# First attention: band tables in a PSUM bank of their own, and another order on ScalarE and PE

**Trace summary.** One profiled execution on the slowest core, in us unless ns is written; L12 is line 12 of the kernel. 1 busy time (PEld: TensorE's weight loads), 2 busy tenths in 40 slices (PEclk: granted clock), 3 DMA queues, 4 the chain that ended last, 5 costly groups with the idle time before them and its releaser, 6 DMA issues. The chain is left out here.

```text
span 3222.3 us, 65079 instructions
## 1 busy us (share of the span) xinstructions
PE 2513.0 (78%) x22782; PEld 1621.4 (50%) x22782; DVE 2109.0 (65%) x3613; ACT 1545.9 (48%) x2590; POOL 890.2 (28%) x1319
## 2 busy tenths in 40 slices
PE   2799999999947967966867777755888888867667
PEld 1577777777734834835735645632333333235445
DVE  4588888888868638648877567556666556644554
ACT  1466666666635425425844344422544444443443
POOL 2433333333327017010043143102222222221120
PEclk7899999999978978978988898877887777788889
DMA  7555555555512002000021011032111111100000
GB/s 192 126 131 131 131 137 127 130 135 132 126 33 52 7 24 52 7 13 1 1 57 27 15 42 26 15 111 89 40 40 40 40 40 40 40 15 5 9 12 21
DMA packets 250810, 194.00 MB, mean 60 GB/s; under 512 B 64308, under 2 KB 216456, under 8 KB 248616
## 3 DMA queue, kind: packets, MB, share of 16 engines
q1 hardware_dynamic: 250664, 192.03, 23.9%
HBM read 112.70 MB, written 60.25 MB: 54 GB/s over the span
## 5 line engine op out<-in xcount | busy, mean ns | idle before, releaser
L2322 ACT ACTIVATE dh_probT<-dh_tt 128x1024 f32<-128x1024 f32 x288 | 291.5, 1028 | 364.5 <-PE dh_tt L2094 364.5
L754 DVE TENSOR_REDUCE ah_negmax<-ah_scores 128x1 f32<-128x1024 f32 x256 | 313.4, 1224 | 8.8
L2255 DVE TENSOR_REDUCE dh_tile_max<-dh_sa 128x8 f32<-128x1024 f32 x192 | 234.6, 1222 | 108.0 <-PE dh_sa L2059 107.6
L777 ACT ACTIVATE ah_probT<-ah_turned 128x512 f32<-128x512 f32 x256 | 152.9, 597 | 306.5 <-PE ah_turned L651 306.5
L651 PE MATMUL ah_turned<-ident_s,ah_prob 128*128 128x128 f32 x2048 | 281.3, 281 | 18.0 <-ACT ah_prob L798 1.8
L798 ACT ACTIVATE ah_prob<-ah_scores,ah_negmax 128x1024 f32<-128x1024 f32 x256 | 285.1, 1114 | 0.0
L823 POOL TENSOR_TENSOR ah_far<-ah_masks,ah_raw 128x512 f32<-128x512 f32 x128 | 134.3, 1049 | 484.6 <-ACT ah_raw L783 484.2
L739 DVE COPY ah_probT<-ah_turned 128x512 f32<-128x512 f32 x256 | 177.1, 692 | 98.7 <-PE ah_turned L651 98.6
L651 PEld LDWEIGHTS ah_turned<-ident_s,ah_prob 128*128 128x128 f32 x2048 | 220.9, 141 | 39.2 <-ACT ah_prob L798 27.1
L2123 PE MATMUL dh_outp<-dh_probT,dh_v 128*32 128x512 f32 (+3 forms) x1536 | 229.5, 642 | 3.3 <-ACT dh_outT L2327 2.5
L663 PE MATMUL ah_shared<-ah_probT,ah_v 128*32 128x128 f32 x4096 | 165.4, 278 | 40.4 <-ACT ah_raw L783 22.6
(11 more groups left out here) (500 smaller groups left out, 6119.7 us busy)
## 6 DMA issues: line engine op xcount, KB each, us to landing
aa_win<-ah_band SPq DMA_DIRECT2D x128, 256.0 KB, 4.2
ah_pwin<-aa_win SPq DMA_DIRECT2D x128, 192.0 KB, 3.3
ah_cwin<-aa_win SPq DMA_DIRECT2D x128, 192.0 KB, 3.9
ffn0a_v_prev<-ffn0a_v_own SPq DMA_DIRECT2D x14, 520.0 KB, 4.5
ffn1a_v_prev<-ffn1a_v_own SPq DMA_DIRECT2D x14, 520.0 KB, 4.4
dh_q_s<-df_qh SPq DMA_DIRECT2D x64, 96.0 KB
dh_k_s<-df_kh SPq DMA_DIRECT2D x64, 96.0 KB
dh_q_t<-df_qh SPq DMA_DIRECT2D x64, 96.0 KB, 2.4
```

Source lines behind the costliest of these rows:

```text
L754: dve.tensor_reduce(negmax[:, s % 2:s % 2 + 1], row, AX.X, ALU.max, negate=True).then_inc(max_ready, 1)
L777: act.activation(probT[:, s % 2, 0:QT // 2, :], turned[:, 0:QT // 2, :], ACT.Copy).then_inc(kept_a, 1)
L2255: dve.tensor_reduce(dst, src, AX.X, ALU.max).then_inc(s_max, 1)
L2322: act.activation(probT[:, j], tt[:, (TS * par + j) % 2], ACT.Exp).then_inc(exp_done, 1)
```

**Starting point.**

| what | us |
|---|---|
| time, median of 3 runs | 3222.64 (3222.12 to 3231.04) |
| the profiled execution's own time | 3223.94 |
| its span | 3222.3 |
| first exponential of the stage starts | 102.0 |
| last exponential of the stage starts | 899.5 |
| PE busy in 110 to 890 us | 725.07 of 780.00 |
| VectorE busy there | 638.30 |
| ScalarE busy there | 483.35 |
| GpSimd busy there | 278.01 |

**Reference program.**

```python
    q = split_heads(hidden_states @ Wq + bq)          # 2 batches x 16 heads, 1024 rows, 8 per head
    k = split_heads(hidden_states @ Wk + bk)
    v = split_heads(hidden_states @ Wv + bv)
    scale = jnp.sqrt(jnp.asarray(d * scale_factor, hidden_states.dtype))
    scores = jnp.einsum('bhqd,bhkd->bhqk', q, k) / scale
    rel = build_relative_position(S, S, BUCKETS, MAX_REL)      # log buckets, clipped
    pos_k = (rel_embeddings @ Wk + bk).reshape(2 * ATT_SPAN, nH, d)
...
    c2p_att = jnp.einsum('bhqd,hpd->bhqp', q, pos_k)
    c2p = take_along_axis(c2p_att, clip(rel + ATT_SPAN, 0, 2 * ATT_SPAN - 1))
    p2c_att = jnp.einsum('bhkd,hpd->bhkp', k, pos_k)
    p2c = swapaxes(take_along_axis(p2c_att, clip(-rel + ATT_SPAN, 0, 2 * ATT_SPAN - 1)))
    scores = scores + (c2p + p2c) / scale
    probs = jax.nn.softmax(scores, axis=-1)
    ctx = jnp.einsum('bhqk,bhkd->bhqd', probs, v)
    out = ctx @ Wo + bo + hidden_states                # then a layer norm
```

**Modification.** Band tables and results no longer share PSUM banks: `bands` gets one bank, the result and the gathered result share another, `sums`. For the tables to fit in one bank, the 129th column of each is dropped: the constant that it held is now the end column of the table itself (the first one on one side, the last on the other), and the masks change sign. In a step ScalarE now takes the exponential first, then evicts the turned probabilities, then copies the band. PE writes the band tables between base scores and product with V, behind its wait for the bank to be emptied. VectorE waits for one more gather before it copies the result. The core of the diff (left out are the sizes P + 1 and P + 3 that become P and P + 2 in the preparation):

```diff
@@ attn_a_constants @@
-        s[NPOS - 1, P] -= 1
-        s[0, P] += 1
-        s[NPOS - 1, P + 1] = 1
-        s[0, P + 2] = 1
+        s[NPOS - 1, P] = 1
+        s[0, P + 1] = 1
     row, j = np.arange(P)[:, None] % 64, np.arange(P)[None, :]
-    mask_c = (64 - j > row).astype(np.float32)
-    mask_p = (row + j - 64 >= 64).astype(np.float32)
+    mask_c = -(64 - j > row).astype(np.float32)
+    mask_p = -(row + j - 64 >= 64).astype(np.float32)
...
@@ -523,10 +521,10 @@
         masks = st.sb("masks", [P, 2, P])
         scores = st.ps("scores", [P, 2, 2, 512])
         turned = st.ps("turned", [P, QT, P])
-        BW = 2 * (P + 1)
-        shared = st.ps("shared", [P, 2, 512])
-        outp = shared[:, 0, BW:BW + P]
-        ctxp = shared[:, 1, BW:BW + QT * HD].rearrange("p (t e) -> p t e", t=QT)
+        bands = st.ps("bands", [P, 2, 2, P])
+        sums = st.ps("sums", [P, 512])
+        outp = sums[:, 0:P]
+        ctxp = sums[:, P:P + QT * HD].rearrange("p (t e) -> p t e", t=QT)
         mask_loaded = st.sem("mask_loaded")
         band_ops, base_ops = ([st.sem(f"{n}_ops{i}") for i in range(2)] for n in ("band", "base"))
         ops_clear = st.sem("ops_clear")
@@ -615,10 +613,8 @@
 
                     for k in range(2):
                         ts = slice((2 * pair + k) * P, (2 * pair + k + 1) * P)
-                        pe.matmul(shared[:, k, 0:P + 1], qb_s[:, par, ts], tb_s[:, par, 0:P + 1], start=True,
-                                  stop=True)
-                        mm = pe.matmul(shared[:, k, P + 1:BW], kb_s[:, par, ts], tb_s[:, par, P + 1:BW],
-                                       start=True, stop=True)
+                        pe.matmul(bands[:, k, 0, :], qb_s[:, par, ts], tb_s[:, par, 0:P], start=True, stop=True)
+                        mm = pe.matmul(bands[:, k, 1, :], kb_s[:, par, ts], tb_s[:, par, P:2 * P], start=True, stop=True)
                     mm.then_inc(band_mm, 1)
 
                 def base(s):
@@ -683,22 +679,19 @@
                         if not (first and s < 2):
                             pe.wait_ge(probs_ready, n - 1)
                         base(s)
-                        if more and 1 <= t <= PAIRS:
+                        if more and t < PAIRS:
+                            if t == 0:
+                                pe.wait_ge(band_ops[1 - par], 48 * (i + 1 + par))
                             pe.wait_ge(band_raw, PAIRS * (2 * i + par + 1) + t)
+                            band_tiles(t, 1 - par)
+                        if t == 3:
+                            since(pe, ctx_kept, 2 * i + par)
                         if not (first and s < 2):
                             times_v(*back(i, s, 2, NSTEP))
                         if not (first and s < 3):
                             add_parts(*back(i, s, 3, NSTEP))
                         if not (first and s < 1):
                             turn(n - 1, s - 1)
-                        if more and t < PAIRS:
-                            if t == 0:
-                                pe.wait_ge(band_ops[1 - par], 48 * (i + 1 + par))
-                            if not (first and s < 2):
-                                pe.wait_ge(out_kept, n - 1)
-                            if t == 2:
-                                since(pe, ctx_kept, 2 * i + par)
-                            band_tiles(t, 1 - par)
 
                 pe.wait_ge(mask_loaded, 48)
                 pe.wait_ge(corners, 6)
@@ -719,7 +712,7 @@
             def _(dve):
                 def keep_out(n, s):
                     dve.wait_ge(pv_done, n + 1)
-                    since(dve, gathered, n - 1)
+                    since(dve, gathered, n)
                     dve.tensor_copy(outT[:, s % 2, :], outp).then_inc(out_kept, 1)
 
                 def invert(g, par):
@@ -780,16 +773,11 @@
 
                     act.wait_ge(band_mm, pairs)
                     since(act, band_kept, pairs - 2)
-                    act.activation(raw[:, pair % 2].rearrange("p k s c -> p k (s c)"), shared[:, :, 0:BW],
-                                   ACT.Copy).then_inc(band_raw, 1)
+                    act.activation(raw[:, pair % 2], bands[:], ACT.Copy).then_inc(band_raw, 1)
 
                 def run(i, first, last):
                     for s in range(NSTEP):
                         n, par, t = NSTEP * i + s, s // QT, s % QT
-                        if not (first and s < 1):
-                            keep_turned(n - 1, s - 1)
-                        if t < PAIRS and not (last and par == 1):
-                            keep_band(t, PAIRS * (2 * i + par + 1) + t + 1)
                         act.wait_ge(max_ready, n + 1)
                         if not (first and s < 2):
                             act.wait_ge(probs_turned, n - 1)
@@ -798,6 +786,10 @@
                         act.activation(prob[:, s % 2, :], scores[:, s % 2, :, :].rearrange("p b c -> p (b c)"), ACT.Exp,
                                        bias=negmax[:, s % 2:s % 2 + 1],
                                        accum_out=rowsum[:, s // QT, s % QT:s % QT + 1]).then_inc(probs_ready, 1)
+                        if not (first and s < 1):
+                            keep_turned(n - 1, s - 1)
+                        if t < PAIRS and not (last and par == 1):
+                            keep_band(t, PAIRS * (2 * i + par + 1) + t + 1)
 
                 for pair in range(PAIRS):
                     keep_band(pair, pair + 1)
@@ -820,11 +812,12 @@
                     since(pool, band_kept, pairs - 1)
                     pair_of = raw[:, pair % 2]
                     mask = masks[:].rearrange("p (k s) c -> p k s c", k=1).to_broadcast([P, 2, 2, P])
-                    pool.tensor_tensor(far[:], mask, pair_of[:, :, :, P:P + 1].to_broadcast([P, 2, 2, P]),
-                                       ALU.mult).then_inc(far_masked, 1)
+                    ends = pair_of.rearrange("p k s c -> p k (s c)")[:, :, 0:2 * P:2 * P - 1]
+                    ends = ends.rearrange("p k (s o) -> p k s o", o=1).to_broadcast([P, 2, 2, P])
+                    pool.tensor_tensor(far[:], mask, ends, ALU.mult).then_inc(far_masked, 1)
                     pool.wait_ge(far_masked, pairs)
                     dst = band[:, :, 2 * pair:2 * pair + 2, :].rearrange("p s k c -> p k s c")
-                    pool.tensor_tensor(dst, pair_of[:, :, :, 0:P], far[:], ALU.add).then_inc(band_kept, 1)
+                    pool.tensor_tensor(dst, pair_of, far[:], ALU.add).then_inc(band_kept, 1)
 
                 pool.memset(q_s[:], 0.0).then_inc(ops_clear, 1)
                 pool.memset(qb_s[:], 0.0).then_inc(ops_clear, 1)
```

More of the change, by code:

```diff
@@ L209, in attn_a_constants @@
 def attn_a_constants():
-    sel_c = np.zeros((NPOS, P + 3), np.float32)
-    sel_p = np.zeros((NPOS, P + 3), np.float32)
+    sel_c = np.zeros((NPOS, P + 2), np.float32)
+    sel_p = np.zeros((NPOS, P + 2), np.float32)
     for j in range(P):
@@ L248, in attn_a @@
         kf = st.dram("kf", (2, G, FARROWS, SEQ), BF16)
-        tab = st.dram("tab", (G, STACK, 2 * (P + 1)), BF16)
+        tab = st.dram("tab", (G, STACK, 2 * P), BF16)
         SKEW = P * (2 * P + 1)
@@ L266, in attn_a_prepare @@
         relT = st.sb("relT", [D, NPOS])
-        sel = st.sb("sel", [NPOS, 2, P + 3])
+        sel = st.sb("sel", [NPOS, 2, P + 2])
         head_of = st.sb("head_of", [D, HEADS])
         posk = st.sb("posk", [NPOS, D])
-        table = st.sb("table", [D, 2, P + 3])
+        table = st.sb("table", [D, 2, P + 2])
         far_w = st.sb("far_w", [D, 2, 2, HEADS])
-        tparts = st.sb("tparts", [D, 2, 3, P + 1], BF16)
-        trest = st.sb("trest", [D, 2, P + 1])
+        tparts = st.sb("tparts", [D, 2, 3, P], BF16)
+        trest = st.sb("trest", [D, 2, P])
         val = st.sb("val", [D, 2, TOK])
@@ L345, in _ @@
                         rows = tab[b * HEADS:(b + 1) * HEADS].rearrange("h (e r) c -> (h e) r c", e=HD)
-                        for dst, src in stacked(rows[:, :, side * (P + 1):(side + 1) * (P + 1)], tparts[:, side], order):
+                        for dst, src in stacked(rows[:, :, side * P:(side + 1) * P], tparts[:, side], order):
                             sp.dma_start(dst, src).then_inc(stored, 16)
@@ L374, in _ @@
                 for side in range(2):
-                    mm = pe.matmul(banks[:, 1 + side, 0:P + 3], posk[:], sel[:, side, :], start=True, stop=True)
+                    mm = pe.matmul(banks[:, 1 + side, 0:P + 2], posk[:], sel[:, side, :], start=True, stop=True)
                 mm.then_inc(table_mm, 1)
@@ L413, in _ @@
                 dve.wait_ge(table_mm, 1)
-                dve.tensor_copy(table[:, 0, :], banks[:, 1, 0:P + 3]).then_inc(table_ready, 1)
-                dve.tensor_scalar(table[:, 1, :], banks[:, 2, 0:P + 3], inv_scale, None, ALU.mult).then_inc(table_ready, 1)
+                dve.tensor_copy(table[:, 0, :], banks[:, 1, 0:P + 2]).then_inc(table_ready, 1)
```

(11 more changed lines are left out.)

**Forecast.** The longest loop through PE, VectorE and ScalarE was taken to bound the first attention: 27.3 us a head against 25.0, 2.3 us times 32 heads, 75 us more, giving 3298 us, 3256 to 3340 in 8 of 10 cases.

**Effect.** The edit cost 1.3% of the run time.

The changed kernel takes 3268.09 us (median, 3263.15 to 3270.67), beside 3224.68 us for the kernel before in the same comparison: a ratio of 1.0129, 95% interval 1.0115 to 1.0143. It is slower by 43 us, where 75 had been forecast. The prediction was 3298 us with a range of 3256 to 3340.

The account below looks back on a forecast made before the run.

Parts of the forecast that it names:

- a loop of two steps: First attention's head loop: eviction waits for the newer tile's maximum, product with V for eviction; 6.42 us, 3.21 a step.
- PE's wait for the band bank: In three band steps PE waits before product with V: band copy 0.59 us more, band matmuls 0.24.
- 27.3 us a head: First attention's eight steps: 4 x 6.42 + 2 x 0.83 us, against 25.0 before.
- To the first product with V 0.19: Term of the two-step loop: from eviction to first product with V, 0.19 us (417.92 to 418.11).
- From there to the next base scores 1.88: Term of the two-step loop: first product with V through gather and turn to next base scores, 1.88 us.
- The gain that the change does hold: Four band steps a head: band copy (0.59 us) leaves between eviction and exponential; some 0.25 us a band step if eviction isn't held.
- DMA would keep its slack: Outside the loop: GpSimd, DMA and the other stages were to keep their slack; no size given.
- The way by which the kernel could have become faster: Maximum ready before turned tile in most steps, eviction not held: 3190 us; chance of faster by over 0.3% 0.10.
- the old ring: ScalarE before the change: eviction once PE has turned the probabilities, band table, then exponential; 3.13 us a step on average.

**Why the prediction was right, and where it was off.**

The kernel became slower by 1.29% (interval 1.15% to 1.43%), 3268 us where 3298 had been forecast, within the range.

- **The main cause: the eviction of one tile stands behind the exponential of the next, which closes a loop of two steps, and in the band steps PE's wait for the band copy makes that loop longer.** ScalarE works in program order. It takes the exponentials, evicts half of each turned tile of probabilities from PSUM and, in the first four steps of a head (the band steps), copies the band table. With the exponential of tile n ahead of the eviction of tile n-1, the eviction waits for the maximum of tile n, product with V waits for the eviction, and the base scores of tile n+2 come behind them on PE. That loop measures 6.17 us for two steps, 3.08 a step, where the plain steps took 2.88 us before. In the band steps it was 7.0 us and more. The Trainium skill, "PSUM — Partial Sum Buffer", section "Engine vs sequencer instructions", says the queues of ScalarE, VectorE and GpSimd are strict FIFO; the trace agrees: at 435.13 us the eviction started only behind the exponential, though VectorE had begun on its half of the same turned tile at 434.97.
- **The loss needs both parts, and this is shown by the steps within a head.** From the exponential of tile 0 to that of tile 7 a head took 21.6 us before and 22.7 in the changed kernel. With ScalarE's order alone put back (eviction, band copy, exponential) it was 21.7 (plain steps 2.88, band steps 3.39), with PE's order alone put back (band matmuls behind the turn) 21.6, with both back and only the new banks kept 21.6. The whole times, 1.0012, 1.0021 and 1.0010 times the kernel before, don't separate these cases: they come from another chip, on which the DMA queue very likely held all of them at 25.5 to 25.6 us a head (it waited for other engines for at most 2.5 of 780 us), and where the changed kernel was not run.
- **PE's wait for the band bank was forecast rightly, in mechanism and size.** The claim was 0.83 us on the loop where PE must find the one band bank emptied before product with V; measured were 0.81 us (4.29 against 3.48 from exponential to base scores), 0.49 of it band copy. With PE's order alone put back the plain steps' loop stayed at 6.17 us and that of the band steps fell to 6.4, 3.2 a step beside the 3.37 of before: the loop then costs 0.2 us in each plain step and gives 0.17 in each band step.
- **The size was too large, by the loop's terms.** The loss forecast was 75 us and 43 were measured. The sum had 6.42 us for two steps and 27.3 us a head; measured were 6.17 and 26.2. Two terms were too large. "To the first product with V 0.19" measured 0.05 (435.72 to 435.77): in the kernel before that product also stood behind VectorE's half of the eviction, which ended at 418.01 and not 417.92, and behind PE's own base scores, which ended at 418.04. "From there to the next base scores 1.88" measured 1.73 (435.77 to 437.50): the old number held 0.13 us in which PE waited for an exponential before it could turn, and such a wait goes when the exponential comes earlier (gather to turn is 0.25 us now, 0.38 before). Together they are 0.29 us too much, and the other terms 0.04 too little. The net 0.25 us, four times a head and for 32 heads, is 32 us, and 3298 less 32 is 3266. That this lands on the measured 3268 is in part luck: the stage lost 37 us and not the 43 that this sum leaves, and some 8 us came from behind it.
- **The gain that the change does hold was named rightly and is real.** Taking the band copy (0.59 us, 0.49 to the start of the next instruction) from between eviction and exponential shortens a band step: with eviction, exponential, band copy in this order the band steps took 2.88 to 2.91 us instead of 3.37. The prediction had priced this at 0.25 us a band step; it is 0.46 to 0.49. The change took that copy out by a move that also turned exponential and eviction about, and only taking the copy out pays.
- **That DMA would keep its slack was wrong, without harm to the forecast.** There was no slack to keep. A round of the DMA queue, the loads, stores and window loads of one head, took as long as the 25.0 us of a head in the kernel before (24.93 from 429.36 to 454.29 us), and from 110 to 890 us the queue waited for GpSimd for only 1.3 us. The changed kernel has longer heads, its queue waited 36.2 us for GpSimd, and it isn't held by it. But a kernel with shorter steps is: with both orders put back and the band copy last on ScalarE the whole was 1.0011 times the kernel before, as PE waited at the start of many heads, 2.67 us in the one whose timeline was read, and then ran at half clock. Only with some loads moved into the queue's wait for its store as well did it reach 3169.27 us, ratio 0.9820 (0.9803 to 0.9836). The Trainium skill, "Perfetto Trace Analysis", section "What "DMA-bound" means", counts an issuing engine's queue that is solid with DMA slices as one way of being bound by DMA. In the kernel with the band copy last the trace agrees only in part: the queue set the pace with the DMA engines busy for 0.53 of the stage (window 103 to 918 us), but for 255.6 of 780 us it waited for its own stores instead of issuing.
- **The way by which the kernel could have become faster didn't happen.** It asked for the maximum to be ready before the turned tile. ScalarE waited for the maximum ahead of all 256 exponentials, 337.7 us in all, and for the turned tile ahead of the eviction only 15.3 us.

Open: of the 44.8 us between the two profiled spans, 8 lie behind this stage, in code that wasn't touched. The stretch of a later attention (from its first exponential to its last product with V) took 638.0 us in the one profile of the kernel before and 644.0 in that of the changed kernel. It took 642.8 to 644.6 in the six other profiled executions too, in whatever order the first attention worked. So it isn't the orders. Whether the new code brings it about from afar, or the one profile of before is a short one, was not settled. The kernel before took 20 us longer on the second chip than on the others (3244.6 and 3224.7 us); a longer round of the queue there, and so late windows at a head's start, would fit that, but it has no profile there.

**What to carry to other kernels.**

Before an instruction is moved ahead of another on an in-order engine, write down the loop that the new order closes over two steps, from the wait of the moved one round to itself, and compare it with the old ring in every kind of step, also those that had no problem. If only one instruction is in the way (here the band copy), move that one behind the critical pair and leave the pair's order alone. When a loop gets shorter, add up the next one beforehand, the DMA queue's issues and its waits for its own stores among it: here it was as long as the first, 25.0 us, and took back a gain of 1.8%. When variants are compared, look at the steps where they differ before the whole times: here four variants were equal in the whole because another loop held them.

**What the runs showed of the hardware that was not expected.**

- During a stand of PE of 2.67 us (432.30 to 434.97) the granted clock fell: it read 0.98 in the microsecond from 433 and 0.50 in the next, and it was back only in the microsecond from 444, with PE at work from 434.97 on. So a late transfer cost a second time, in matmuls at half speed. Over 110 to 890 us the clock read 0.94 in that kernel, and 1.00 in the kernel before and in the changed one.
- ScalarE starts its next instruction some 0.1 us before the last one's end: evictions of 0.60 us followed by another instruction cost 0.49 us (450.08 to 450.57).
- Issuing is a cost in itself: two small loads of the far rows (9 KB each) hold the DMA queue for 1.7 to 1.9 us, and a head's operand loads for 9.1 us, more than a third of a head.
